# Context weights, inner bias and three own tiles moved from the start of the context stage into the last steps of the second attention

## The chip, the cores and the metric

The program runs on the 8 cores of one Trainium2 chip. Each core takes one batch entry and one quarter of its rows for the last part; there is no exchange between cores. The metric is the device time of the slowest core in microseconds (us). Engines are called PE (TensorE), DVE (VectorE), ACT (ScalarE), POOL (GpSimd) and SP (SyncE, which issues the transfers).

## The reference

Two decoder layers over x (2 x 2048 x 512), each an attention, a cross attention over 77 context rows and a feed-forward part, each on a layer norm and with a residual. What the change touches is the second layer's attention (its end) and its cross attention:

```python
def _L1_xattn_ref(encoder_hc, decoder_hq, w_sim, b_sim, W_qv, b_qv):
    w1, w2, w3 = (w_sim[:d], w_sim[d:2 * d], w_sim[2 * d:])
    Sim = (encoder_hc @ w1)[:, :, None] + (decoder_hq @ w2)[:, None, :] + einsum('bid,bjd->bij', encoder_hc * w3, decoder_hq) + b_sim[0]
    A = softmax(Sim, axis=2)
    hq_hat = einsum('bij,bjd->bid', A, decoder_hq)
    Batt = softmax(max(Sim, axis=2), axis=1)
    hc_bar = einsum('bi,bid->bd', Batt, encoder_hc)[:, None, :]
    hc_hat = broadcast_to(hc_bar, encoder_hc.shape)
    feats = concatenate([encoder_hc, hq_hat, encoder_hc * hq_hat, encoder_hc * hc_hat], axis=-1)
    return feats @ W_qv + b_qv
...
x = x + _L1_attn_ref(layernorm(x), ...)
x = x + _L1_xattn_ref(layernorm(x), ctx_1024, ...)
x = x + _L1_ffn_ref(layernorm(x), ...)
```

`encoder_hc` is the normalised x, `decoder_hq` the context.

## The kernel before

A tile is 128 rows of x; `TB` = 16 tiles. Every core works all 16 tiles up to the end of the second attention, and from there its `OWN` = 4 tiles, held in `own`. Operands of matmuls are split into a high and a low bf16 part (names ending in h and l), and three products stand for one f32 product.

**Second attention** (`l1_attention`). Each engine has a list of (lag, stage) pairs. `run_stages` goes through steps i = 0, 1, ... and in each step through the list in its written order, calling a stage with tile t = i - lag. So the order within a list sets the order of an engine's instructions, and the last steps, in which the early stages have run out of tiles, form a drain. Engines wait for each other by semaphores (`reached`, `freed`), each working strictly in its order. In the drain, tile 15 still passes: `turn_probs` (L1800), `attend` (L1811), `turn_a` (L1656), `high_a` and `low_a` (L1557, L1436), `out_projection` (L1745), `residual` on DVE (L1527, the new x), `new_statistics` (L1389), `new_scale` on POOL (L1327), `new_normalise` on ACT (L1563), `turn_new` (L1687), `high_new` (L1570), `low_new` (L1400), `similarity` (L1697, L1700) and `sim_tops` (L1406). `choose` on POOL (L1341, L1343) and `choose_last` on DVE (L1521) add up the core's own tiles with weights 0 or 1.

**Context stage** (`l1_context_and_ffn`), a block of its own: a barrier of all engines stands before it (DVE's first row there is L2050). Its order is written out call by call for each engine. It takes the own tiles through layer norm (`statistics`, `layernorm_scale`, `normalise`), transposition (`turn_xn` L2371, `high_xn`, `low_xn`), `similarity` (L2386, L2389), `tops`, `exponentials`, `divide` (L2098), `turn_probs` (L2441), `context_means` (L2450), `product`, `high_z`, `low_z`, `project_context` (L2465, L2469) and `project` (L2477). Beside that it makes `context_w1` (context times a weight, L2396), `inner_bias` (16 matmuls of one column each, L2415), and over all 16 tiles `weighted_sums` (L2425) and `mean` (L2434), out of which DVE scales weights that have come by DMA (`scaled_weights`, L2079); `project` needs these. After it come the inner projection and the experts.

## Time and profile before

| | |
|---|---|
| median of the runs | 1120.33 us |
| profiled execution, its own time | 1120.09 us |
| span of its slowest core (core 2) | 1118.2 us |
| PE / DVE / ACT / POOL busy | 88% / 68% / 58% / 33% of the span |
| last tile of the attention done (last L1406) | 932.35 us after the span's start |
| context stage begins (L2050) | 933.71 us |
| `project` begins (L2477) | 981.25 us |

The span runs from the first to the last instruction of the core; 1.9 us of the execution's time lie around it. The granted clock is TensorE's: 1.00 is 2.4 GHz, 0.50 is 1.2 GHz. A matmul of f32 operands appears as two records.

### The profile page before, as it was taken

What the parts mean: (1) busy time and instruction counts of PE and PEld (TensorE: products, weight loads), DVE (VectorE), ACT (ScalarE), POOL (GpSimd) and SP (SyncE); (2) the same over time, 40 slices, a digit from 0 to 9 for tenths busy, and PEclk for the clock granted to TensorE, in tenths of its full rate; (3) what the DMA queues carried; (4) which work ended last, traced back from release to release, by engine and by line L of the source; (5) the groups of instructions that cost most, each with busy time, mean ns of one, the idle gap of its engine ahead of it and who ended that gap; (6) DMA issues with size and microseconds to landing.
All of it is one profiled execution on the core that took longest, in us unless ns stands there. A gap on an engine that the chain in (4) does not pass through costs nothing. (4 is left out here: it accounts for less than half of the span.)

```text
span 1118.2 us, 24935 instructions; the slowest of 8 cores (1107.5 to 1118.2 us)
## 1 busy us (share of the span) xinstructions
PE 980.1 (88%) x9640; PEld 662.1 (59%) x9707; DVE 759.1 (68%) x1565; ACT 648.2 (58%) x1422; POOL 363.4 (33%) x635
## 2 busy tenths in 40 slices
PE   4999976899989847989869999999999867999996
PEld 2454434666656524434447777787777743677885
DVE  4435425579999736799837888888888854455653
ACT  3334227767666737988957657666665523127763
POOL 2433422113334215788730122322322223142000
PEclk9999997899999979999989999999999977799999
DMA  8501700000000060000020000100000005013551
GB/s 273 147 2 54 247 0 2 1 1 2 1 2 2 2 182 17 1 1 1 1 82 2 2 2 3 40 3 2 2 2 2 2 1 183 32 39 132 193 161 44
DMA packets 13454, 52.24 MB, mean 47 GB/s; under 512 B 2635, under 2 KB 2891, under 8 KB 10008
## 3 DMA queue, kind: packets, MB, share of 16 engines
q1 hardware_dynamic: 12904, 47.49, 13.1%
q10 hardware_dynamic: 432, 3.15, 0.9%
q8 instruction: 78, 1.28, 0.4%
q14 instruction: 40, 0.33, 0.1%
HBM read 49.58 MB, written 1.05 MB: 45 GB/s over the span
## 5 line engine op out<-in xcount | busy, mean ns | idle before, releaser
L643 ACT ACTIVATE x_probs<-x_banks,x_ntop 128x77 f32<-128x77 f32 x256 | 79.1, 334 | 22.2 <-DVE x_ntop L525 22.2
L1105 PE MATMUL f_banks<-store_first,f_qxT 128*128 128x512 bf16 x125 | 40.9, 409 | 24.5 <-ACT f_qxT L1041 24.4
L1115 PE MATMUL f_banks<-store_store,f_qhT 128*128 128x512 bf16 x248 | 57.3, 379 | 2.7 <-DVE all_x L1026 1.5
L2154 DVE TENSOR_TENSOR store_store<-store_store 128x1024 bf16<-128x1024 f32 x30 | 37.2, 1241 | 27.8 <-ACT store_store L2239 27.6
L990 DVE SCALAR_TENSOR_TENSOR f_hid<-f_banks,store_scale,f_b 128x512 f32<-128x512 f32 x64 | 45.3, 745 | 14.5 <-DMA f_b<-in_b_f 8.8
L643 ACT ACTIVATION_READ_ACCUMULATOR x_probs<-x_banks,x_ntop 128x1 f32 x256 | 55.1, 215 | 0.0
L1753 PE MATMUL a_banks<-a_xh,store_wh 128*128 128x128 bf16 x512 | 50.7, 223 | 3.2 <-ACT a_v L1615 1.8
L2523 PE MATMUL l_banks<-all_x,store_store 128*128 128x256 bf16 x384 | 47.6, 274 | 4.2 <-DVE all_x L2217 3.2
L1753 PE MATMUL a_banks<-a_xl,store_wh 128*128 128x128 bf16 x512 | 50.6, 222 | 0.0
L1753 PE MATMUL a_banks<-a_xh,store_wl 128*128 128x128 bf16 x512 | 50.4, 222 | 0.0
L346 PE MATMUL a_banks<-a_wh,a_xl 128*128 128x512 bf16 x191 | 50.0, 384 | 0.0
L346 PE MATMUL a_banks<-a_wh,a_xh 128*128 128x512 bf16 x186 | 49.4, 385 | 0.4
L346 PE MATMUL a_banks<-a_wl,a_xh 128*128 128x512 bf16 x187 | 49.1, 381 | 0.3
L997 DVE TENSOR_REDUCE f_ah<-f_hid 128x1 f32<-128x2048 f32 x16 | 36.6, 2285 | 16.1 <-ACT f_hid L1053 15.8
L471 POOL TENSOR_TENSOR x_var_eps<-x_mv,all_eps 128x1 f32<-128x1 f32 x16 | 3.0, 190 | 134.8 <-DVE x_mv L503 134.8
L663 ACT COPY x_pT<-x_banks 77x512 f32<-77x512 f32 x64 | 35.1, 584 | 20.3 <-PE x_banks L744 20.3
L733 PE MATMUL x_banks<-l_keys,x_qT 128*128 128x308 f32 x128 | 45.0, 439 | 0.0
L1053 ACT ACTIVATE f_hid<-f_hid 128x2048 f32<-128x2048 f32 x16 | 30.6, 1910 | 24.0 <-DVE f_hid L990 24.0
L235 DVE TENSOR_SCALAR l_q_hat<-a_banks,a_rnorm 128x512 f32<-128x512 f32 x16 | 12.0, 751 | 47.4 <-POOL a_rnorm L206 47.4
L1115 PEld LDWEIGHTS f_banks<-store_store,f_qhT 128*128 128x128 bf16 x256 | 24.9, 98 | 32.3 <-DVE all_x L1026 1.6
L744 PE MATMUL x_banks<-all_ident,x_probs 128*77 128x128 f32 x256 | 39.2, 287 | 4.6 <-DVE x_probs L536 4.6
L2523 PEld LDWEIGHTS l_banks<-all_x,store_store 128*128 128x128 bf16 x384 | 37.4, 98 | 9.9 <-DVE all_x L2217 4.0
(402 smaller groups left out, 2929.9 us busy)
## 6 DMA issues: line engine op xcount, KB each, us to landing
store_store<-in_w_f SPq DMA_DIRECT2D x32, 512.0 KB, 3.8
store_store<-in_w_f SPq DMA_DIRECT2D x8, 1024.0 KB, 16.0
all_x<-in_x SPq DMA_DIRECT2D x16, 256.0 KB, 3.9
store_store<-in_w_x SPq DMA_DIRECT2D x4, 1024.0 KB, 8.9
store_store<-in_w_a ACTq DMA_DIRECT2D x3, 1024.0 KB, 11.3
store_store<-in_w_x0q SPq DMA_DIRECT2D x1, 1024.0 KB, 8.1
store_store<-in_w_x0k SPq DMA_DIRECT2D x1, 1024.0 KB, 10.6
store_store<-in_w_x0v SPq DMA_DIRECT2D x1, 1024.0 KB, 13.0
```

The source lines that it names most:

```text
L346: mm = nc.tensor.matmul(bank, s[:, p, c, :], half[:, j, c, :], start=n + c == 0, stop=n == 2 and c == DC - 1)
L643: e = nc.scalar.activation(probs[:, p, h], psS(j)[:, n], ACT.Exp, bias=ntop[:, p, h:h + 1], accum_out=total[:, p, h:h + 1])
L663: nc.scalar.copy(pT[:, g % 2].rearrange("k n t -> k (n t)"), psP(g)).then_inc(pT_ready, 1)
L733: nc.tensor.matmul(psS(j), qT[:, p, j, :], x0.keys[:, j].rearrange("p (n k) -> p n k", n=HC), start=False, stop=True).then_inc(scores, 1)
L744: mm = nc.tensor.transpose(psP(g)[:, n * P:(n + 1) * P], probs[:, p, g * HC + n, :], ident[:])
L990: nc.vector.scalar_tensor_tensor(out=hid[:, p, cols], in0=psH(n), scalar=ffn.scale[:, t:t + 1], in1=b1[:, cols], op0=ALU.mult, op1=ALU.add ...
L997: nc.vector.tensor_reduce(ah[:, p, 0:1], hid[:, p], AX_X, ALU.max, apply_absolute_value=True).then_inc(toph_ready, 1)
L1105: mm = nc.tensor.matmul(psH(n), qxT[:, p, c, :], ffn.up(c)[:, n * D:(n + 1) * D], start=c == 0, stop=c == DC - 1)
L1115: mm = nc.tensor.matmul(psY, qhT[:, p, c, :], ffn.down(c), start=c == 0, stop=c == FC - 1)
L1753: mm = nc.tensor.matmul(bank[:, j * P:(j + 1) * P], w[:, weight, c, j * P:(j + 1) * P], s[:, p, c, :], start=n + c == 0, stop=n == 2 and c ...
L2154: nc.vector.tensor_tensor(wl[:, r].rearrange("p w c t -> p (w c t)"), raw[:, r], wh[:, r].rearrange("p w c t -> p (w c t)"), ALU.subtract) ...
L2523: mm = nc.tensor.matmul(psE(j), w[:, r, 1, j], s[:, g % 2], start=f == 0 and n == 0, stop=f == FC - 1 and n == 2, skip_group_check=True)
```

## The change

Four things of the context stage go to the drain of the attention. `context_w1` stands on PE in step 19, ahead of `turn_probs` of tile 15. `inner_bias` stands on PE in step 20, ahead of `turn_a` of tile 15. Of the own tiles 0, 1 and 2 the statistics, scale, normalisation, transposition and split (`own_tile`) stand at the ends of the lists in steps 19, 20 and 21; they use PSUM bank 1 alone and weight rooms that are no longer needed. The matching copies (`keep_context`, DVE's `inner_bias`) go with them. The context stage then begins with `similarity` of own tile 0; only own tile 3 (`LEFT`) is normalised there, and the calls of each engine are written in another order. Number and shapes of instructions stay as they were.

```diff
+        def own_tile(stage):
+            return lambda t, p: stage(t % OWN, p) if TB - OWN <= t < TB - 1 else None
...
+            def own_statistics(k, p):
+                dve.wait_ge(chosen, TB - OWN + k + 1)
+                nc.vector.bn_stats(own_stats[:, p, :], own[:, k]).then_inc(own_stats_done, 1)
...
+            def low_own(k, p):
+                reached(dve, own_high, k)
+                flat = "p c t -> p (c t)"
+                nc.vector.tensor_tensor(late.own_l[:, k].rearrange(flat), psOwn, late.own_h[:, k].rearrange(flat),
+                                        ALU.subtract).then_inc(own_low, 1)
...
             run_stages(dve, [(4, shift), (3, read_memory(0)), (5, low_a), (6, finish(choose_last)), (6, new_statistics),
+                             (7, own_tile(own_statistics)),
...
-                             (5, once(common_row)), (10, each(low_inner))])
+                             (5, once(common_row)), (10, each(low_inner)),
+                             (5, finish(inner_bias)), (7, own_tile(low_own))])
...
+            def own_normalise(k, p):
+                reached(act, own_rs_ready, k, 4, 4)
+                nc.scalar.activation(late.own_n[k // 2][:, k % 2], own[:, k], ACT.Identity, scale=own_rs[:, p, 1:2],
+                                     bias=own_rs[:, p, 3:4]).then_inc(own_ready, 1)
+            def high_own(k, p):
+                reached(act, ownT_psum, k)
+                nc.scalar.copy(late.own_h[:, k].rearrange(flat), psOwn).then_inc(own_high, 1)
...
-                             (9, each(high_inner))])
+                             (9, each(high_inner)),
+                             (7, own_tile(own_normalise)), (7, own_tile(high_own)), (4, finish(keep_context))])
...
+            def turn_own(k, p):
+                reached(pe, own_ready, k)
+                pe.wait_ge(v_ready, TB)
+                own_freed(pe, own_low, k, back=1)
+                for c in range(DC):
+                    mm = nc.tensor.transpose(psOwn[:, c * P:(c + 1) * P], late.own_n[k // 2][:, k % 2, c * P:(c + 1) * P], ident[:])
+                mm.then_inc(ownT_psum, 1)
+            def context_w1():
+                pe.wait_ge(m_ready, TB * 2 * HC)
+                pe.wait_ge(late.w1_in, 16)
+                for c in range(DC):
+                    mm = nc.tensor.matmul(psW, late.ctxT[:, c], late.raw_w[:, c], start=c == 0, stop=c == DC - 1)
+                mm.then_inc(late.cw_psum, 1)
+            def inner_bias():
+                pe.wait_ge(m_ready, TB * 2 * HC)
+                pe.wait_ge(late.inner_in, 16)
+                for j in range(DC):
+                    for c in range(DC):
+                        mm = nc.tensor.matmul(psBias[:, j:j + 1], late.raw_inner[:, c, j * P:(j + 1) * P],
+                                              late.norm[:, 1, c:c + 1], start=c == 0, stop=c == DC - 1)
...
-            run_stages(pe, [(5, once(common_row)), (3, turn_sk), (3, read_memory(0)), (5, turn_a), (2, queries), (4, turn_probs), (3, sum_update(0)),
+            run_stages(pe, [(5, once(common_row)), (3, turn_sk), (3, read_memory(0)), (5, finish(inner_bias)), (5, turn_a), (2, queries),
+                            (4, finish(context_w1)), (4, turn_probs), (3, sum_update(0)),
...
-                            (6, turn_new), (5, out_projection), (3, sum_update(1)), (3, local_scores)])
+                            (6, turn_new), (5, out_projection), (3, sum_update(1)), (3, local_scores),
+                            (7, own_tile(turn_own))])
...
             def project_context(k, p):

-                if k == 0:
-                    pe.wait_ge(late.cw_kept, 1)
                 if k == 1:
-                    pe.wait_ge(late.bias_ready, 1)
+                    pe.wait_ge(hc_ready, 1)
...
+            similarity(0, 0)
             turn_tops()
-            context_w1(0)
             spread_peak()
...
```

The order of instructions on PE in the drain, from the transposition of a of tile 14 (L1656) to that of tile 15 (L1656 again), before. L1800 is `turn_probs`, L1811 `attend`, L1687 `turn_new`, L1745 `out_projection`:

```order
L1656 MATMUL a_banks<-all_ident,a_a 128x128 x4
L1800 MATMUL a_banks<-all_ident,store_store 128x128 x8
L1697 MATMUL a_banks<-store_parts,store_first_rows 128x77
L1700 MATMUL a_banks<-store_gh,store_store 128x77 x8
L1700 MATMUL a_banks<-store_gl,store_store 128x77 x4
L1811 MATMUL a_banks<-store_store 64x66 x16
L1687 MATMUL a_banks<-all_ident,all_x 128x128 x4
L1745 MATMUL a_banks<-store_wh,a_ah 128x512 x4
L1745 MATMUL a_banks<-store_wh,a_al 128x512 x4
L1745 MATMUL a_banks<-store_wl,a_ah 128x512 x4
L1656 MATMUL a_banks<-all_ident,a_a 128x128 x4
```

The same stretch with the change, from the row behind that first transposition on (lines have moved: L1787 is `context_w1`, L1897 `turn_probs`, L1842 `out_projection`, L1779 `turn_own`, L1796 `inner_bias`):

```order
L1787 MATMUL a_banks<-store_store,store_ctxT 77x512 x4
L1897 MATMUL a_banks<-all_ident,store_store 128x128 x8
L1767 MATMUL a_banks<-store_parts,store_first_rows 128x77
L1770 MATMUL a_banks<-store_gh,store_store 128x77 x8
L1770 MATMUL a_banks<-store_gl,store_store 128x77 x4
L1908 MATMUL a_banks<-store_store 64x66 x16
L1757 MATMUL a_banks<-all_ident,all_x 128x128 x4
L1842 MATMUL a_banks<-store_wh,a_ah 128x512 x4
L1842 MATMUL a_banks<-store_wh,a_al 128x512 x4
L1842 MATMUL a_banks<-store_wl,a_ah 128x512 x4
L1779 MATMUL a_banks<-all_ident,store_wh 128x128 x4
L1796 MATMUL a_banks<-store_norm,store_store 128x1 x16
```

`context_w1` now stands ahead of `turn_probs` of tile 15, and `turn_own` and `inner_bias` between `out_projection` of tile 14 and `turn_a` of tile 15, which is the next row.

The last rows of DVE's list before, from `low_new` of tile 14 on (L1527 `residual` of tile 15, L1521 `choose_last`, L1389 `new_statistics`):

```order
L1400 TENSOR_TENSOR store_store<-a_banks,store_store 128x512
L1527 TENSOR_TENSOR all_x<-a_banks,all_x 128x512
L1521 SCALAR_TENSOR_TENSOR all_own<-all_x,store_mine,all_own 128x512
L1389 BN_STATS a_new_stats<-all_x 128x6
L62 COPY all_carried<-all_minus_half 128x1
L1393 BN_AGGR a_new_mv<-a_new_stats 128x2
L1406 TENSOR_REDUCE store_ntop<-a_banks 128x1
L1400 TENSOR_TENSOR store_store<-a_banks,store_store 128x512
L1406 TENSOR_REDUCE store_ntop<-a_banks 128x1
```

The same with the change (L1578 `residual`, L1444 `inner_bias`, L1438 `low_own`, L1572 `choose_last`, L1419 `new_statistics`, L1428 `own_statistics`):

```order
L1451 TENSOR_TENSOR store_store<-a_banks,store_store 128x512
L1578 TENSOR_TENSOR all_x<-a_banks,all_x 128x512
L1444 TENSOR_TENSOR store_inner_bias<-a_banks,store_attn_bias 128x4
L1438 TENSOR_TENSOR store_wl<-a_banks,store_wh 128x512
L1572 SCALAR_TENSOR_TENSOR all_own<-all_x,store_mine,all_own 128x512
L1419 BN_STATS a_new_stats<-all_x 128x6
L62 COPY all_carried<-all_minus_half 128x1
L1423 BN_AGGR a_new_mv<-a_new_stats 128x2
L1428 BN_STATS store_store<-all_own 128x6
L62 COPY all_carried<-all_minus_half 128x1
L1432 BN_AGGR store_store<-store_store 128x2
L1457 TENSOR_REDUCE store_ntop<-a_banks 128x1
```

`low_own` of own tile 1 stands between `residual` of tile 15 and `new_statistics` of tile 15; behind this piece another `low_own` (tile 2) stands ahead of the last `sim_tops`.

The first rows of PE in the context stage before (L2403 and L2408 find the peak, L2422 and L2425 are `weighted_sums`):

```order
L2403 MATMUL l_banks<-all_ident,l_col 1x128
L2396 MATMUL l_banks<-store_store,store_ctxT 77x512
L2408 MATMUL l_banks<-l_col,all_ones 128x1
L2396 MATMUL l_banks<-store_store,store_ctxT 77x512 x3
L2371 MATMUL l_banks<-all_ident,l_own_n 128x128 x8
L2422 MATMUL l_banks<-l_col,all_ones 128x1
L2425 MATMUL l_banks<-all_x,l_weights 32x512 x16
L2386 MATMUL l_banks<-store_parts,store_first_rows 128x77
L2389 MATMUL l_banks<-store_gh,store_wh 128x77 x4
L2389 MATMUL l_banks<-store_gh,store_wl 128x77 x4
L2389 MATMUL l_banks<-store_gl,store_wh 128x77 x4
```

The same with the change (L2467 and L2470 `similarity`, L2505 `turn_probs`, L2514 `context_means`):

```order
L2467 MATMUL l_banks<-store_parts,store_first_rows 128x77
L2470 MATMUL l_banks<-store_gh,store_wh 128x77 x4
L2470 MATMUL l_banks<-store_gh,store_wl 128x77 x4
L2470 MATMUL l_banks<-store_gl,store_wh 128x77 x4
L2476 MATMUL l_banks<-all_ident,l_col 1x128
L2481 MATMUL l_banks<-l_col,all_ones 128x1
L2505 MATMUL l_banks<-all_ident,l_probs 77x128
L2467 MATMUL l_banks<-store_parts,store_first_rows 128x77
L2470 MATMUL l_banks<-store_gh,store_wh 128x77 x4
L2470 MATMUL l_banks<-store_gh,store_wl 128x77 x4
L2470 MATMUL l_banks<-store_gl,store_wh 128x77 x4
L2514 MATMUL l_banks<-l_pT,l_ctx_rows 128x128 x4
```

`similarity` of own tile 0 is now first, two tiles' similarities stand ahead of `weighted_sums`, and `context_w1`, three `turn_xn` and `inner_bias` are gone from here.

## Rows read from the trace of the kernel before

**Rows 1.** Spans and mean granted clock by core: the slowest core.
```profile
core 2: 1118.2 us, clock 0.949
```

**Rows 2.** Stretches of core 2: length, then busy time of each engine, clock, DMA.
```profile
904.00:910.00 6.00, 5.69 (x58) 5.32 (x60) 1.65 (x7) 2.15 (x5) 1.14 (x4) 0.53 0.00 0
...
929.00:941.00 12.00, 8.97 (x29) 3.75 (x29) 4.67 (x17) 2.92 (x5) 3.99 (x15) 0.53 0.40 131
941.00:952.00 11.00, 9.61 (x108) 6.38 (x106) 5.26 (x14) 5.38 (x13) 5.22 (x7) 1.00 0.99 379
952.00:967.00 15.00, 13.66 (x62) 10.71 (x64) 6.03 (x13) 3.31 (x10) 4.75 (x4) 0.57 0.04 16
```

**Rows 3.** Timeline of PE, drain: start, duration, line, records, idle before.
```profile
900.21 0.66 PE L1656 MATMUL a_banks<-all_ident,a_a 128*128 128x128 f32 x4
904.25 1.97 PE L1800 MATMUL a_banks<-all_ident,store_store 128*128 128x128 f32 x8 [3.39 <-ACT store_store L1620]
...
912.32 0.60 PE L1656 MATMUL a_banks<-all_ident,a_a 128*128 128x128 f32 x4
...
918.46 1.11 PE L1687 MATMUL a_banks<-all_ident,all_x 128*128 128x128 f32 x4 [5.05 <-ACT all_x L1563]
...
928.76 1.12 PE L1687 MATMUL a_banks<-all_ident,all_x 128*128 128x128 f32 x4 [4.25 <-ACT all_x L1563]
931.28 0.25 PE L1697 MATMUL a_banks<-store_parts,store_first_rows 96*128 96x77 bf16 x1 [1.40 <-DVE store_store L1400]
```

**Rows 4.** Timeline of DVE, drain and first row of the context stage.
```profile
899.34 1.25 DVE L1486 TENSOR_TENSOR store_memory<-a_banks,store_memory 32x132 f32<-32x132 f32 x4
...
913.58 0.69 DVE L1436 TENSOR_TENSOR a_al<-a_banks,a_ah 128x512 bf16<-128x512 f32 x1 [0.36 <-ACT a_ah L1557]
...
930.53 0.69 DVE L1400 TENSOR_TENSOR store_store<-a_banks,store_store 128x512 bf16<-128x512 f32 x1 [3.98 <-ACT store_store L1570]
...
933.71 0.17 DVE L2050 TENSOR_REDUCE l_col<-store_ntop 128x1 f32<-128x16 f32 x1 [1.13 <-PEq L87]
```

**Rows 5.** Timeline of POOL, drain: end of choosing tile 14.
```profile
914.97 1.26 POOL L1343 TENSOR_TENSOR all_own<-all_own,a_picked 128x512 f32<-128x512 f32 x1
```

**Rows 6.** Timeline of ACT, drain: tile 15 normalised and its high part.
```profile
927.90 0.81 ACT L1563 ACTIVATE all_x<-all_x,a_new_rs 128x512 f32<-128x512 f32 x1 [7.71 <-POOL a_new_rs L1327]
929.92 0.58 ACT L1570 CAST store_store<-a_banks 128x512 bf16<-128x512 f32 x1 [1.21 <-PE a_banks L1687]
```

**Rows 7.** Timeline of PE, context stage.
```profile
934.11 1.91 PE L2396 MATMUL l_banks<-store_store,store_ctxT 128*77 128x512 f32 x2
...
940.99 1.04 PE L2371 MATMUL l_banks<-all_ident,l_own_n 128*128 128x128 f32 x8
...
942.07 3.64 PE L2425 MATMUL l_banks<-all_x,l_weights 128*32 128x512 f32 x32
945.64 0.21 PE L2386 MATMUL l_banks<-store_parts,store_first_rows 96*128 96x77 bf16 x1
...
949.78 1.13 PE L2450 MATMUL l_banks<-l_pT,l_ctx_rows 77*128 77x128 f32 x8
...
955.35 6.83 PE L2415 MATMUL l_banks<-store_norm,store_store 128*128 128x1 f32 x32
...
974.35 1.02 PE L2465 MATMUL l_banks<-store_wide,l_pT 77*128 77x512 f32 x2
...
977.80 1.02 PE L2465 MATMUL l_banks<-store_wide,l_pT 77*128 77x512 f32 x2
...
981.25 0.38 PE L2477 MATMUL l_banks<-store_wh 128*128 128x512 bf16 x1
```

**Rows 8.** Timeline of DVE, context stage: probabilities of two tiles, first scaled weight.
```profile
947.25 0.56 DVE L2098 TENSOR_SCALAR l_probs<-l_expo,l_inv 128x77 f32<-128x77 f32 x1
...
949.23 0.26 DVE L2098 TENSOR_SCALAR l_probs<-l_expo,l_inv 128x77 f32<-128x77 f32 x1
...
951.02 0.75 DVE L2079 SCALAR_TENSOR_TENSOR all_x<-store_store,l_hc 128x512 f32<-128x512 f32 x1 [0.82 <-DMA store_store<-in_w_x]
```

More of the change, by code:

```diff
@@ L1984, in whole_xn @@
             def whole_xn(k, p):
[L1986 removed]
+                if k == LEFT:
+                    pool.wait_ge(xl_ready, 1)
                 own_freed(pool, z_ready, k)
@@ L2170, in _ @@
             peak()
[L2171 removed]
+            statistics()
+            tops(0, 0)
             top_of_all()
[L2173 removed]
+            aggregate()
+            divide(0, 0)
             minus_peak()
[L2175 to L2183 removed]
             tops(1, 1)
             divide(1, 1)
[L2186 to L2188 removed]
+            low_xn()
+            inverse_sum()
             product(0, 0)
@@ L2192, in _ @@
             low_z(0, 0)
-            scaled_weights(1)
             product(1, 1)
@@ L2196, in _ @@
             divide(3, 1)
-            inner_bias()
             low_z(1, 1)
+            keep_means()
+            scaled_weights(0)
+            product(2, 0)
+            scaled_weights(1)
+            low_z(2, 0)
             low_scaled_weights(0)
-            product(2, 0)
+            product(3, 1)
             low_scaled_weights(1)
-            low_z(2, 0)
             scaled_weights(2)
-            product(3, 1)
             low_z(3, 1)
+            scaled_weights(3)
             low_scaled_weights(2)
-            scaled_weights(3)
             low_scaled_weights(3)
@@ L2536, in last_projection @@
                 mm.then_inc(n_psum, 1)
+            similarity(0, 0)
             turn_tops()
-            context_w1(0)
             spread_peak()
-            for c in range(1, DC):
-                context_w1(c)
-            turn_xn(0, 0)
-            turn_xn(1, 1)
-            weighted_sums()
-            similarity(0, 0)
-            turn_xn(2, 0)
+            turn_probs(0, 0)
             similarity(1, 1)
-            turn_xn(3, 1)
-            mean()
-            turn_probs(0, 0)
-            similarity(2, 0)
             context_means(0, 0)
             turn_probs(1, 1)
+            turn_xn()
+            weighted_sums()
+            similarity(2, 0)
+            context_means(1, 1)
+            turn_probs(2, 0)
             similarity(3, 1)
-            context_means(1, 1)
-            inner_bias()
-            turn_probs(2, 0)
             project_context(0, 0)
+            mean()
+            turn_probs(3, 1)
             context_means(2, 0)
             project_context(1, 1)
-            turn_probs(3, 1)
             context_means(3, 1)
```

188 lines of the change are left out of this document (93 added, 95 removed).

## The prediction, made before the change was run

> **What bounds the kernel now.** I began with the spans of the cores: core 2 is the slowest [rows 1], and the profiled execution took 1120.09 us with it. So the sum is made on core 2, against 1120.09; the median of the runs shown, 1120.33, is 0.24 us more. Then the stretches, to see where PE is idle or held at its lower clock: from 904 to 910, from 929 to 941 and from 952 to 967 the granted clock is near 0.5, between them 1.00 [rows 2]. The timelines tell why. In the drain PE waits 3.39 us for the exponentials of tile 15, 5.05 us for the normalised tile 14 and 4.25 us for tile 15, and comes out of each at half rate: eight records of L1800 take 1.97 us, four of L1687 1.11 [rows 3]. One tile goes through all engines there and nobody has other work. In the context stage PE is busy nearly all the time, so there PE's work and its clock set the end: L2396 runs from 934.11 to 940.99, 6.9 us, and L2415 takes 6.83 us, both at the lower level [rows 2, 7]. The stage takes 981.25 - 933.71 = 47.5 us up to `project` [rows 4, 7]. What lies behind `project` keeps its instructions and order, and shifts as a whole.
>
> **The drain, part by part.** *`context_w1`* is 6.9 us at half clock, about 3.4 at the upper level (estimate: half). It can start when the transposition ends at 900.87 and the memory has been added up at 900.59 [rows 3, 4], and the wait that it fills lasts 3.39 us [rows 3]. So it costs nothing, and the wait in front of the fall of the clock is gone: `turn_probs` and what follows up to `out_projection` of tile 14 should run at the upper level, about 1 us less on L1800 alone and 2.2 us less by the start of that projection (at most half of the 5.7 us between 904.25 and 909.95).
>
> *`inner_bias`* is 3.4 us at the upper level. It stands ahead of `turn_a` of tile 15, which began at 912.32 [rows 3]; with 2.2 us won and 0.5 for `turn_own` it would begin at about 914.2. So `low_a` moves from 913.58 to about 915.5 [rows 4]. Behind `low_a` on DVE are the statistics of tile 14, and POOL, ACT and PE wait for those. Before, POOL was held by the choosing of tile 14 until 916.23 [rows 5]; now the statistics come last, and the chain L1327, L1563, L1687 starts about 0.8 us later than before. If the clock does not rise, `inner_bias` takes 6.8 and nothing is won ahead of it: then it is about 6.2 us. If the tile were not delayed at all, it would be 2.2 us less than before. I take +0.8, since the rows around 904 have the same engine at work without a pause before it.
>
> *Own tile 1.* On DVE `inner_bias` and `low_own` stand between `residual` of tile 15 and its statistics. `low_own` waits for `turn_own` (about 0.55 at the upper level, half of 1.11), the copy on ACT (0.58) and takes 0.69 itself [rows 3, 4, 6]; that makes 1.85 us behind the projection where 0.73 was: +1.1 us for everything behind it (POOL's scale, ACT, PE's last `turn_new`).
>
> *Own tile 2.* On PE `turn_own` now stands ahead of the last `similarity`. ACT normalises the own tile only behind the high part of tile 15, 0.81 us, and the transposition takes 1.1 at half clock [rows 3, 6]; `similarity`, which waited 0.75 us from the end of that high part for the low part, waits 1.95. The last `sim_tops` is then queued behind `low_own`. Together +1.4 us. Statistics of the own tiles on DVE and their scale on POOL lie in waits there (3.98 and 7.71 us [rows 4, 6]) and cost nothing; own tile 0 lies in front of `inner_bias` and is in the sum above.
>
> So the stage begins 0.8 + 1.1 + 1.4 = **3.3 us later**, bounds 0.3 (-2.2 for the first) and 8.7 (6.2 for it).
>
> **The context stage.** T is its start, PE at the lower clock as before.
> - Opening. From `similarity` of tile 0 to the first `context_means` it was 945.64 to 949.78, 4.1 us [rows 7]. I take the same: the transpositions between are gone, but PE is at half rate, and on ACT the exponentials of all means are queued ahead of the copy of the probabilities. Then `context_means` 1.9 (twice 1.13, less the overlap), a `turn_probs` 0.4 and the one `turn_xn` left, 1.1: `weighted_sums` begins at T + 7.5. POOL's whole tiles need no wait now.
> - `weighted_sums`: 3.6 us at the upper level [rows 7], 7.1 at the lower. PE had worked from 934 to about 941, 7 us, before the clock rose [rows 2]; I let it rise at T + 13, near the end of these sums, and take 6.5: T + 14.0.
> - Tile 2's `similarity`, top, exponentials, probabilities: 945.64 to 947.81, 2.2 us for tile 0 before [rows 7, 8]. `low_z` of tile 0 is queued behind them on DVE, 0.7: `project_context` of tile 0 begins at T + 16.9.
> - From there PE is the bound. One `project_context` takes 977.80 - 974.35 = 3.45 us [rows 7], four 13.8; two `context_means` 2.2; `mean`, eight one-column records, and a transposition 1.1 (a quarter of 6.83, halved for the clock, and 0.25). Sum 17.1: **`project` at T + 34.0**.
>
> A wait is new: `project_context` of tile 1 waits for `keep_means` (hc_ready), and all of PE's later work is queued behind it. `mean` ends at about T + 21.5, DVE copies four columns, and PE comes there at T + 22.5 behind `turn_probs` and `context_means`. It costs nothing unless DVE is over 0.9 us late. Bounds of the stage: T + 30.6 when the clock is up from T + 7.5, T + 39 when it rises at T + 23, or T + 53 when it does not rise before `project`.
>
> Two of the probabilities' scalings show what POOL does to DVE: 0.56 us at 947.25 and 0.26 at 949.23 [rows 8]; my 2.2 us hold the longer one. The Trainium skill (SBUF — State Buffer, Terms) says that VectorE and GpSimd share a port pair, and that the one that comes late fully blocks. By that rule an opening in which POOL adds from the first moment slows DVE's scalings, and the trace agrees: 0.56 beside a POOL addition, 0.26 without. By the shorter row the 2.2 us would be 1.9.
>
> **The sum.** 47.5 - 34.0 = 13.5 us less in the stage, 3.3 more in the drain, net 10.2. 1120.09 - 10.2 = 1109.9, and with 0.24 for the median 1110.
>
> **The rivals.**
> 1. *The clock rises late in the stage.* From T to T + 17 PE has short work in pieces, and in the stretch from 952 to 967 it stayed at 0.57 though it was busy 13.66 of 15 us, 6.83 of these with one-column matmuls [rows 2, 7]; what it does there is no sure way up. If the clock comes only 6 us into `project_context`, at T + 23, I add 0.6 for the sums, 1.4 for the pieces up to `project_context` and 3 for the six microseconds at half rate: T + 39, **1115**. For it: the opening is transpositions, 77-column and one-column work. Against: `weighted_sums` is dense, and at 941 the clock had risen after such work.
> 2. *The drain costs nothing.* The upper clock lasts in the drain and rises early in the stage: 0.3 in the drain, T + 31: **1104**. Against it are the two waits of 4 to 5 us for ACT, which stay.
> 3. *A transfer takes PE's place.* The last of the two weights for `scaled_weights` came at 951.02, T + 17.3, and DVE waited 0.82 us for it [rows 8]. Now it is wanted only at about T + 22, so there are some 4.5 us of room. The change also frees SP of its wait for `context_w1`, so the 1 MB of the next weight is issued ahead of time and competes. If it came 10 us later, `project` would wait: **1115**. Against: the same bytes in the same order.
> 4. *Slower than before.* The clock falls in the drain, where 4 us of waiting still follow `inner_bias`, and does not come back in the stage until behind `project`. Price: 17.1 us of PE's work at double price and 2 ahead of it (T + 53), and the drain's 8.7 in place of 3.3: 1110 + 19 + 5.4 = **1134**. It decides from a loss of 10.2 us on: with the drain as I have it the clock would have to stay down for 20 us longer, to T + 34. The longest stretch at the lower level in these rows is 15 us, and over six of it were one-column work which now lies elsewhere.
>
> **How the numbers follow.** Forecast 1110 (own range 1106 to 1114): 0.55. Rival 1: 0.20. Rival 2: 0.11. Rival 3: 0.07. Rival 4 and mishaps like it: 0.07. The range runs from 1103 (rival 2) to 1119 (rival 1 with 4 of the 5.4 us by which the drain's upper bound is dearer), and takes in the first four. Faster by over 2% (below 1097.9; about what a measurement of this kernel can tell from no change) needs 22 us, more than rival 2 has: 0.04. Slower by over 2% (above 1142.7): 0.02. Within: 0.94.
>
> **What would show it.** In the profile after: `context_w1` (L1787) in the former wait of PE, ending with the exponentials, and `turn_probs` behind it at about 1.0 us; L1796 3.4 us long, with `turn_a` some 2 us later than before; the last `sim_tops` 3 us later than 932.35; the clock at about 0.5 up to T + 13 and 1.00 from there; `project` at T + 34. I am wrong if L1796 takes 6.8 us, if the clock is low during `project_context`, or if PE in the stage waits for DVE or a transfer instead of working.

## The result and the profile after

The changed kernel takes **1110.57 us** (median) against 1120.33 of the kernel before on the same chip: ratio **0.991**, 95% interval 0.9892 to 0.9927. Forecast were 1110, range 1103 to 1119. The profiled execution took 1109.29 us. All times and ratios here leave out executions in which the cores of a die ran slower at a lower clock; experiment 11 has only two others and so no interval.

The slowest core is now core 6; before it was core 2 [rows 1]. Core and span:

```profile
core 6: 1107.5 us, clock 0.955
core 7: 1100.5 us, clock 0.959
```

To compare cores I cut the span of each at four rows of its timelines: `turn_a` of tile 14 on PE, the last `sim_tops` on DVE (between them: the drain), the first DVE row of the context stage, and `project` on PE (between these: the stage). What lies behind `project` takes 135.7 to 137.0 us on every core of every kernel here. Microseconds, cores 0 to 7:

| | drain | mean | stage | mean |
|---|---|---|---|---|
| before | 32.2 28.7 32.1 28.7 31.6 28.7 32.4 28.7 | 30.4 | 45.2 46.7 47.5 47.0 45.4 45.0 48.5 48.1 | 46.7 |
| after | 37.1 35.4 37.1 37.1 37.1 35.4 35.4 37.1 | 36.5 | 32.1 32.2 32.1 32.8 32.1 32.2 32.3 30.5 | 32.0 |

So as a mean over the cores the stage gave back 14.6 us and the drain took 6.1 of them. From slowest core to slowest core it is 15.2 less in the stage (47.5 to 32.3), 3.3 more in the drain (32.1 to 35.4) and 1.4 us by which core 6 came later to `turn_a` of tile 14: 10.5 of the 10.7 us between the two spans.

The drain on PE of core 6, to be laid beside [rows 3] (start, duration, records, idle time before): L1787 is `context_w1`, L1897 `turn_probs` of tile 15, L1796 `inner_bias`, L1726 `turn_a` of tile 15, L1757 the last two `turn_new`, L1767 the last `similarity`.

```profile
902.07 3.61 PE L1787 MATMUL a_banks<-store_store,store_ctxT 128*77 128x512 f32 x8
905.63 1.09 PE L1897 MATMUL a_banks<-all_ident,store_store 128*128 128x128 f32 x8
...
911.84 4.07 PE L1796 MATMUL a_banks<-store_norm,store_store 128*128 128x1 f32 x32
915.77 1.09 PE L1726 MATMUL a_banks<-all_ident,a_a 128*128 128x128 f32 x4
...
921.44 1.11 PE L1757 MATMUL a_banks<-all_ident,all_x 128*128 128x128 f32 x4 [3.73 <-ACT all_x L1616]
...
932.12 1.11 PE L1757 MATMUL a_banks<-all_ident,all_x 128*128 128x128 f32 x4 [4.74 <-ACT all_x L1616]
...
935.53 0.27 PE L1767 MATMUL a_banks<-store_parts,store_first_rows 96*128 96x77 bf16 x1
```

`context_w1` fills the former wait to the end, `turn_probs` starts without idle time and runs at the upper level. `inner_bias` begins so too, but takes 4.07 us, and the four records of `turn_a` behind it take 1.09 where the tile before took 0.66. (On the other seven cores the block took 4.16 to 4.73 us.) The stretches of the same core show the clock (length, busy time of PE, PEld, DVE, ACT, POOL, then the granted clock; compare [rows 2]):

```profile
906.00:912.00 6.00, 5.97 (x75) 4.37 (x73) 3.83 (x10) 3.18 (x5) 2.22 (x8) 1.00 0.01 3
912.00:916.00 4.00, 4.00 (x33) 4.00 (x33) 0.98 (x2) 1.07 (x2) 2.84 (x2) 0.86 0.00 0
916.00:924.00 8.00, 4.26 (x25) 2.89 (x25) 3.17 (x9) 2.70 (x4) 2.22 (x8) 0.50 0.00 0
...
938.00:950.00 12.00, 9.53 (x65) 6.60 (x69) 4.70 (x15) 3.35 (x10) 7.12 (x11) 0.54 0.79 239
950.00:971.00 21.00, 20.69 (x134) 11.46 (x127) 12.26 (x22) 8.47 (x17) 5.79 (x5) 1.00 0.40 149
```

From 912 to 916 PE is busy without a gap, with one-column matmuls, and yet the clock falls; it is at 0.50 when the statistics' chain goes through, and again in the stage's opening.

DVE of core 6, for [rows 4]: `low_a` of tile 15, and the first row of the stage.

```profile
917.51 0.69 DVE L1487 TENSOR_TENSOR a_al<-a_banks,a_ah 128x512 bf16<-128x512 f32 x1 [4.17 <-ACT a_ah L1610]
...
938.41 0.17 DVE L2156 TENSOR_REDUCE l_col<-store_ntop 128x1 f32<-128x16 f32 x1 [1.18 <-PEq L87]
```

The stage on PE, for [rows 7]: first `context_means`, `weighted_sums`, first `project_context`, `mean`, last `project_context`, `project`.

```profile
943.61 2.08 PE L2514 MATMUL l_banks<-l_pT,l_ctx_rows 77*128 77x128 f32 x8 [1.58 <-DMA l_ctx_rows<-in_ctx_rows]
...
946.90 4.65 PE L2489 MATMUL l_banks<-all_x,l_weights 128*32 128x512 f32 x32
...
954.07 1.10 PE L2527 MATMUL l_banks<-store_wide,l_pT 77*128 77x512 f32 x2
...
957.59 0.95 PE L2498 MATMUL l_banks<-l_col,all_x 128*128 128x1 f32 x8
...
967.24 1.02 PE L2527 MATMUL l_banks<-store_wide,l_pT 77*128 77x512 f32 x2
...
970.70 0.38 PE L2539 MATMUL l_banks<-store_wh 128*128 128x512 bf16 x1
```

Behind 954.07 there is no idle time of PE; at 943.61 there is one that was not in the prediction, a transfer. Cores 1, 3, 5 and 6 have this wait (1.34 to 1.72 us), the others none, and yet the stages of the four (32.2 to 32.8) are hardly longer than those of cores 0, 2 and 4 (32.1): there `weighted_sums` begins earlier, at T + 7.1, but takes 5.9 us and ends at T + 13.0, as on core 6.

One more row of the kernel before, of core 1, belongs here: `turn_probs` of tile 15, which on core 2 came out of the same wait at half rate (1.97 us, [rows 3]).

```profile
899.02 1.09 PE L1800 MATMUL a_banks<-all_ident,store_store 128*128 128x128 f32 x8 [3.38 <-ACT store_store L1620]
```

On cores 1, 3, 5 and 7 of before `turn_probs` ran at the upper level behind the same wait, and these are the four drains of 28.7. The prediction was worked on core 2, which had lost it.

### The profile page after: what moved, and what is told of

It is laid out like the page before. It is cut to its first block and busy times, and to the rows that moved or that the text cites. A ratio compares the mean times of both kernels' runs of the same rounds, so it can differ in the third digit from the quotient of the medians.

```text
span 1107.5 us, 25000 instructions; the slowest of 8 cores (1100.5 to 1107.5 us)
## 1 busy us (share of the span) xinstructions
PE 976.1 (88%) x9707; PEld 656.5 (59%) x9707; DVE 760.2 (69%) x1565; ACT 649.0 (59%) x1422; POOL 364.7 (33%) x635
## 5 line engine op out<-in xcount | busy, mean ns | idle before, releaser
L2255 DVE TENSOR_TENSOR store_store<-store_store 128x1024 bf16<-128x1024 f32 x30 | 37.2, 1240 | 27.9 <-ACT store_store L2333 27.8
L990 DVE SCALAR_TENSOR_TENSOR f_hid<-f_banks,store_scale,f_b 128x512 f32<-128x512 f32 x64 | 45.4, 746 | 13.3 <-DMA f_b<-in_b_f 8.5
L1053 ACT ACTIVATE f_hid<-f_hid 128x2048 f32<-128x2048 f32 x16 | 30.6, 1910 | 23.0 <-DVE f_hid L990 23.0
```

Of the source, the lines that this page charges most:

```text
L990: nc.vector.scalar_tensor_tensor(out=hid[:, p, cols], in0=psH(n), scalar=ffn.scale[:, t:t + 1], in1=b1[:, cols], op0=ALU.mult, op1=ALU.add ...
L2255: nc.vector.tensor_tensor(wl[:, r].rearrange("p w c t -> p (w c t)"), raw[:, r], wh[:, r].rearrange("p w c t -> p (w c t)"), ALU.subtract) ...
```

## The experiments

Theory: in the drain the two late additions lie on the chain of the last tiles, `inner_bias` in front of `turn_a` (and it takes the clock down), the own tiles in front of tile 15's statistics and last similarity; in the stage PE's work and clock set the end. Rivals: the drain is longer because of `context_w1` or the clock alone; the stage's gain is the two weights' alone.

**1. `inner_bias` elsewhere.**

```diff
- (3, read_memory(0)), (5, finish(inner_bias)), (5, turn_a), ...
+ (3, read_memory(0)), (5, turn_a), ... (7, similarity), (5, finish(inner_bias)), (4, attend)
```

> Drain means here: from the transposition of a of tile 14 to the last sim_tops (35.4 to 37.1 us on the cores of the changed kernel, 28.7 to 32.4 before); stage means: from the first row of the context stage to project (30.5 to 32.8 and 45.1 to 48.5). This kernel is the changed one with inner_bias on PE moved from ahead of turn_a of tile 15 to behind the similarity of tile 13. Theory: inner_bias ahead of turn_a holds back the split of a and, queued behind it on DVE, the statistics of tile 14, by the 3.8 us between the end of choosing on POOL (915.3) and those statistics (919.1 on core 6). Then the drain falls by 3.3 to 3.8 us to 32 to 33.5, the stage stays, and the time is 1107 to 1108. Rival: the own tiles' stages lengthen the drain and inner_bias only fills a wait: drain and time stay within 0.7 us of the changed kernel (1110.9).

Measured: 1106.65 us, ratio 0.9852 (0.983 to 0.9874); the drain 31.4 us on all cores, stages 31.5 to 32.1 (one 34.7). On PE of core 6 `turn_a` now stands ahead:

```profile
907.19 0.60 PE L1726 MATMUL a_banks<-all_ident,a_a 128*128 128x128 f32 x4
...
908.11 3.70 PE L1796 MATMUL a_banks<-store_norm,store_store 128*128 128x1 f32 x32
```

The place of one block was worth 4 to 5.7 us of drain, more than the 3.3 to 3.8 expected; the theory holds. From `turn_a` to `turn_new` of tile 14 it is now 15.9 us on every core, as on the four cores of before that kept the clock, where the changed kernel has 19.9 to 20.5.

**2. Own tiles one step earlier.** All lags of `own_tile` go from 7 to 6, and `low_own` of the tile before (lag 7) to right behind the statistics.

```diff
-  (7, own_tile(own_statistics)), ... (5, finish(inner_bias)), (7, own_tile(low_own))])
+  (6, own_tile(own_statistics)), (7, own_tile(low_own)), ... (5, finish(inner_bias))])
```

> The changed kernel with the own tiles' statistics, scale, normalisation, transposition and copy one step earlier, and low_own on DVE behind the statistics of the new tile, so that nothing of the own tiles stands ahead of choose_last, of the last statistics or of the last similarity. Theory: these three places cost 1.1 and 1.4 us in the drain, so it falls by about 2.5 us to 33 to 34.6, and the time to about 1108.5. Rival: the own tiles lie in waits wherever they stand: drain unchanged within 0.5 us, 1110.9.

Measured: 1106.76, ratio 0.9857 (0.9836 to 0.9878); drains 31.3 to 31.4 (one 33.2). More than expected, and the rows of PE on core 6 show where part of it comes from: the clock outlasts `inner_bias`, in its old place. It does so on all eight cores (3.63 or 3.64 us, `turn_a` behind it at the upper level); why it does here and not in the changed kernel, no run shows.

```profile
910.41 3.63 PE L1796 MATMUL a_banks<-store_norm,store_store 128*128 128x1 f32 x32
913.90 0.63 PE L1726 MATMUL a_banks<-all_ident,a_a 128*128 128x128 f32 x4
```

**3. Both.** The two diffs together.

> Both moves. Theory (two separate delays on one chain): the drain falls by their sum, 6 us, to 29 to 31 us, and the time to about 1105. Rival (the chain has other work ready to take over, choosing on POOL above all): the drain falls by no more than the better of the two, to 32 us or more, and the time to 1107.

Measured: 1105.72, ratio 0.9849 (0.9823 to 0.9876); drains 28.3 to 30.1, at the theory's numbers or below. The drain is as short as before on four cores with all of the change's work in it. The gains do not simply add, though: as a mean over the cores the single moves took 5.1 and 4.9 us off the drain, both together 7.3, so some of the same delay went with either. The time can't be told from that of the single moves: the latest cores set it, and with stages of 31.0 to 34.1 us these differ from core to core.

**4. The wait of the kernel before, filled.** Before, with four unused matmuls of the shape of `context_w1` ahead of `turn_probs` of tile 15; nothing is moved.

```diff
+ for c in range(DC):
+     nc.tensor.matmul(ps[0:K, 6], late.ctxT[:, c], late.raw_w[:, c], start=c == 0, stop=c == DC - 1)
```

> The kernel before, with four added matmuls of context_w1's shape in PE's wait of 3.4 us ahead of turn_probs of tile 15; their result is not used. Theory: filling that wait keeps the granted clock up behind it, which cost four of the eight cores about 3.3 us (drains 31.6 to 32.4 against 28.7 to 28.8 on the others): all eight drains become 28.7 to 29.0, turn_probs takes 1.1 us everywhere, and as the slowest cores are among the four the time falls by 2 to 3 us to about 1118. Rival: the clock falls for another reason (load of the die, time of the run): still some cores with drains of 32 and turn_probs of 2.0 us, time 1120 to 1121.

Measured: drains 28.5 to 29.1 on all eight cores, 1119.29 us (1121.91 for the kernel before beside it), ratio 0.998 (0.9965 to 0.9996). The stages are 45.0 to 50.6, with a mean of 47.4 where it was 46.7, so about half of the drain's mean gain of 1.6 us is lost again there. What lengthened them was not looked for. On core 2 the fill (L1708) and `turn_probs` behind it:

```profile
903.40 3.60 PE L1708 MATMUL a_banks<-store_store,store_ctxT 128*77 128x512 f32 x8
906.94 1.09 PE L1807 MATMUL a_banks<-all_ident,store_store 128*128 128x128 f32 x8
```

So `context_w1` itself is no cost of the drain: its work there keeps the clock up on the cores that lost it.

**5. `ctx_rows` first.** On top of 3.

```diff
+ sp.dma_start(ctx_rows[:], d["ctx_rows"]).then_inc(rows_in, 16)
  sp.dma_start(bias[:], d["b_x1"]).then_inc(bias_in, 16)
- sp.dma_start(ctx_rows[:], d["ctx_rows"]).then_inc(rows_in, 16)
```

> The kernel with both moves of the drain (inner_bias behind the last similarity, own tiles one step earlier), and in SP's list of the context stage the transfer of ctx_rows now stands ahead of the 256 KB of the bias. There PE waited 1.16 us (1.58 in the changed kernel) for ctx_rows ahead of the first context_means. Theory, that this wait sits on the path of the opening because PE's list is strict: ctx_rows lands about 1 us earlier, the wait falls under 0.3 us, the stage goes from 31.5 to 30.4-31.0 us on the undisturbed cores, the time 0.5 to 1 us under that of the kernel with both moves (1106.7). Rival, that the opening waits for the clock anyway and the sums only start earlier at half rate: the wait goes, but the stage stays at 31.3-31.6 us, since weighted_sums take longer.

Measured: 1104.46, ratio 0.9854 (0.9829 to 0.9879), no difference from 0.9849. PE's wait was 1.16 to 2.89 us on four cores of kernel 3 and is 0.29 to 0.54 on three now; stages 31.0 to 31.8, where they were 31.0 to 34.1. The wait is real, and without it the long stages are gone; a stage below 31 does not come of it. Where kernel 3 had no wait or a short one, the stage stays, as the rival said.

**6. PE's last two long waits filled.** On top of 3, 4 and 15 unused 128x512 matmuls ahead of `turn_new` of tiles 14 and 15.

```diff
+ pe.wait_ge(a_ready, TB)
+ for c in range(n[t - TB + 2]):
+     nc.tensor.matmul(ps[:, 3], wh[:, WO, 0, 0:P], wh[:, WO, c % DC, :], start=True, stop=True)
- (6, turn_new), (5, out_projection)
+ (6, fill([4, 15])), (6, turn_new), (5, out_projection)
```

> The kernel with both moves, and in front of the last two turn_new (tiles 14 and 15) 4 and 15 unused matmuls of 128x512 bf16 into a free bank, 0.22 us each at the upper level, so 0.9 and 3.3 us in waits of 1.1 and 3.8 us. Nothing is computed with them. Theory, that PE's idleness in these waits takes the clock down and that the tail of the drain and the opening of the stage pay for it: the granted clock stays at 1.00 from turn_new of tile 14 to the start of the stage, out_projection of tile 15 takes 1.03 us per four records and not 1.23-1.5, the drain loses 1 to 2 us (28.3-30.1 to 27-28.5), and the stage's opening runs at the upper level in its first 2 us at least, stage 29-31 us. Rival, that the clock falls whatever fills the waits, since DVE, ACT and POOL set the tail: drain 28-30.5, clock under 0.9 at the start of the stage, stage 31-32.

Measured: **1101.56 us, ratio 0.9833** (0.9812 to 0.9854); drains 27.6 to 27.9 on all cores, stages 31.0 to 31.8. PE (fills are L1807) and stretches of core 0:

```profile
909.83 1.56 PE L1807 MATMUL a_banks<-store_wh 128*128 128x512 bf16 x4
...
916.33 3.40 PE L1807 MATMUL a_banks<-store_wh 128*128 128x512 bf16 x15
920.30 0.66 PE L1757 MATMUL a_banks<-all_ident,all_x 128*128 128x128 f32 x4 [0.57 <-ACT all_x L1616]
```

```profile
914.00:920.00 6.00, 5.72 (x40) 2.91 (x37) 3.05 (x8) 1.16 (x2) 1.12 (x4) 1.00 0.00 0
920.00:926.00 6.00, 2.52 (x31) 1.83 (x31) 2.20 (x8) 1.05 (x4) 1.25 (x2) 0.82 0.07 8
926.00:932.00 6.00, 5.84 (x35) 5.05 (x39) 2.08 (x8) 3.09 (x10) 4.72 (x7) 0.50 0.95 331
```

The drain's part held: the drain lost 0.7 to 2.2 us, and with the longer wait filled the clock is at 1.00 from 914 to 920. The stage's part fell, its numbers are the rival's: with 2.5 of 6 us busy from 920 on, the clock is at 0.50 again when the stage opens. (The first fill, behind `inner_bias`, lost the clock on the way: 1.56 us for four records, where four of `out_projection` take 1.03 at the upper level and 1.91 at the lower.)

**7. 5 and 6 together.**

> Both moves, the fills of the waits, and ctx_rows first. Theory, that the gains add: the drain of the filled kernel (27-28.5 us), and a stage 0.5 to 1 us shorter than there: 28.5-30.5 us; time 1102-1105. Rival, that with the clock up the DMA of ctx_rows is no more the last to come (probabilities and their copy are): stage as in the filled kernel within 0.3 us.

Measured: 1101.93, ratio 0.9837 (0.9815 to 0.9858); drains 27.6 to 27.9, stages 31.1 to 31.6. The rival holds: nothing is added.

**8. `inner_bias` back in the stage**, the rest as changed.

```diff
  project_context(0, 0)
  mean()
+ inner_bias()
  turn_probs(3, 1)
```

> The changed kernel with one part undone: inner_bias is back in the context stage, on PE behind project_context of tile 0 and ahead of mean, its copy on DVE behind keep_means. Before, in the stage, its 32 one-column records took 6.83 us and the granted clock was at 0.57 around them; in the drain of the changed kernel they take 4.07 and the clock falls during them. Theory A, that its length there came from the clock that the sparse work ahead of it had left at the lower level: here dense work at 1.00 stands before it, it takes 3.4-4.1 us, the stage goes from 32.3 to 35.5-37 us, and the drain to 31-32 as when it stood behind the last similarity; time 1108-1111, as in the changed kernel. Theory B, that one-column work itself takes the clock down: it takes 4-5 us, project_context behind it starts at about half rate, and the stage is 38-42 us; time 1112-1115.

In the kernel that ran, the block stands behind `mean` and not ahead of it.

Measured: 1112.84, ratio 0.9929 (0.9905 to 0.9954); drains 31.1 to 31.4, stages 37.8 to 40.7 (mean 39.7). PE and stretches of core 4: `mean`, `inner_bias`, then `context_means` and `project_context` of tiles 1 and 2.

```profile
953.23 0.95 PE L2514 MATMUL l_banks<-l_col,all_x 128*128 128x1 f32 x8
954.04 3.71 PE L2495 MATMUL l_banks<-store_norm,store_store 128*128 128x1 f32 x32
...
957.77 1.48 PE L2530 MATMUL l_banks<-l_pT,l_ctx_rows 77*128 77x128 f32 x8
959.03 1.91 PE L2544 MATMUL l_banks<-store_wide,l_pT 77*128 77x512 f32 x2
...
965.47 1.06 PE L2530 MATMUL l_banks<-l_pT,l_ctx_rows 77*128 77x128 f32 x8
```

```profile
948.00:954.00 6.00, 5.64 (x42) 3.60 (x41) 4.01 (x9) 2.60 (x8) 2.44 (x2) 1.00 1.00 387
954.00:960.00 6.00, 6.00 (x45) 5.48 (x45) 1.72 (x5) 0.88 (x2) 0.00 (x0) 0.85 0.06 22
960.00:966.00 6.00, 5.78 (x18) 2.40 (x18) 1.92 (x3) 1.24 (x2) 0.00 (x0) 0.58 0.00 0
```

Stage and time are theory B's: behind dense work at 1.00, with no wait of PE for another engine, one-column matmuls were followed by some seven us at the lower level on core 4. On cores 1, 4 and 6 the block itself still took 3.71, on the other five the clock fell inside it and it took 5.4 to 5.6. It costs 7.6 us of stage as a mean (39.7 - 32.0): 3.7 are its length at the upper level, about 4 come through the clock.

**9. The last gaps of the drain filled too.** On top of 6, six fills on each side of the last `similarity`.

```diff
- (7, similarity), (5, finish(inner_bias))
+ (7, fill([0, 6])), (7, similarity), (7, fill([0, 6])), (5, finish(inner_bias))
```

> The kernel with both moves and filled waits, and 6 unused matmuls (1.3 us at the upper level) more on each side of the last similarity, where PE waits 1.40 us for low_new and 1.45 us for the stage's first row. Nothing is computed with them. In the filled kernel the clock still stood at 0.50 in the stage's opening (window 926 to 932 of core 0), with 2.5 of 6 us busy ahead of it. Theory, that these two waits are what takes it down: the clock is 1.00 from the drain's end on, the opening up to weighted_sums takes about 5 us in place of 7.1, weighted_sums 3.6 in place of 4.86, the stage 28-29 us in place of 31.0-31.7, the time 1098-1100 (ratio about 0.981). Rival, that the opening's own short pieces take the clock down whatever came before: weighted_sums 4.3-4.9 as now, the stage 30.5-31.7, time 1101-1102.

Measured: 1104.88, ratio 0.9867 (0.9852 to 0.9882); drains 27.6 to 27.9, stages 30.3 to 30.6 on four cores and 33.0 to 33.2 on four. The opening on core 7, `turn_probs`, `context_means`, `weighted_sums`:

```profile
935.64 0.50 PE L2515 MATMUL l_banks<-all_ident,l_probs 128*77 128x128 f32 x1 [0.38 <-DVE l_probs L2209]
...
939.05 2.08 PE L2524 MATMUL l_banks<-l_pT,l_ctx_rows 77*128 77x128 f32 x8 [2.06 <-DMA l_ctx_rows<-in_ctx_rows]
...
942.34 5.27 PE L2499 MATMUL l_banks<-all_x,l_weights 128*32 128x512 f32 x32
```

Its stretches at the end of the drain and the start of the stage:

```profile
926.00:932.00 6.00, 5.32 (x38) 2.57 (x36) 1.88 (x6) 1.40 (x2) 1.11 (x4) 1.00 0.00 0
932.00:938.00 6.00, 3.04 (x33) 2.02 (x31) 2.21 (x12) 2.08 (x8) 3.56 (x8) 0.79 0.57 103
```

The clock was 1.00 to the end of the drain, and `turn_probs`, 2 us into the stage, ran at half rate (0.50; at the upper level 0.34 later on the same core) ahead of the wait for the transfer. The theory fell.

The fills have a price of their own, which is in neither the drain nor the stage. Behind the last `similarity` PE does not wait for work that comes to it but for the barrier, which it passes itself. The second six fills hold it up, and with it the stage:

```profile
931.11 1.46 PE L1807 MATMUL a_banks<-store_wh 128*128 128x512 bf16 x6
```

```profile
933.72 0.17 DVE L2166 TENSOR_REDUCE l_col<-store_ntop 128x1 f32<-128x16 f32 x1 [2.17 <-PEq L87]
```

From the last `sim_tops` to this first row it is 2.17 us on every core, 1.17 in experiment 6.

**10. The same with `ctx_rows` first** (the diff of 5).

> The kernel with all waits of the drain's tail filled, and in it ctx_rows ahead of the bias in SP's list. Without that the clock stood at 1.00 up to the stage, and PE then waited 2.06 us for ctx_rows ahead of context_means on core 7, came out at half rate, and four cores had a stage of 33 us, four of 30.4. Theory, that this wait took the clock and the gain: ctx_rows lands about 1 us earlier, the wait is under 1.2 us, all stages are 29-30.5 us, the time 1100-1102. Rival, that the short pieces of the opening take the clock down with or without the wait: stages of 30-33 us as before, weighted_sums 4.3-5.3 us, time 1102.5-1105.

Measured: 1102.91, ratio 0.9832 (0.9791 to 0.9873), not to be told from 6; stages 30.3 to 31.1 on all cores. On core 6:

```profile
938.00 2.08 PE L2524 MATMUL l_banks<-l_pT,l_ctx_rows 77*128 77x128 f32 x8 [0.49 <-DMA l_ctx_rows<-in_ctx_rows]
...
941.29 4.41 PE L2499 MATMUL l_banks<-all_x,l_weights 128*32 128x512 f32 x32
```

Each side is half right: the transfer made the stages of 33 us; but `weighted_sums` still take 4.41 here and do not come to 3.6, so the opening loses the clock without a long wait as well. The stage is 0.8 us shorter than in 6 as a mean (30.6 for 31.4), and the 1.0 us at the barrier takes that back; a fill that ends ahead of it was not tried.

**11. The two weights alone.** Before, with `context_w1` and `inner_bias` in the drain as in 1, all own tiles and the order of the stage as before.

```diff
+ (4, finish(context_w1)), (4, turn_probs), ... (7, similarity), (5, finish(inner_bias))
- context_w1(c), inner_bias(), keep_context()   # in the stage
```

> One part of the change alone: the kernel before, with context_w1 and inner_bias in the drain (context_w1 ahead of turn_probs of tile 15, inner_bias behind the similarity of step 20, where it cost least), and all four own tiles' normalisation left in the context stage as it was before. Theory, that the stage's gain of 14.6 us is that of the two weights (6.9 and 6.8 us of PE at the lower level) and the own tiles' share is small: stage 32-34.5 us, drain 28.7-30.5 (31.4 with the own tiles), time 1104-1107, at least as good as the changed kernel's 1110.9. Rival, that the opening needs the own tiles ready, because statistics, scale, normalisation and transposition pass through four engines one after the other there and PE's list is strict: without context_w1 PE has nothing to do meanwhile, the stage is 36-40 us, time 1108-1113.

Measured: 1112.32 and 1113.59 us; drains 28.6 to 29.1, stages 38.1 to 41.6. These are the rival's numbers or a little above them. The rows that cost, first of DVE (`scaled_weights`), then of PE (`similarity` of tile 3), core 3:

```profile
951.30 0.75 DVE L2107 SCALAR_TENSOR_TENSOR all_x<-store_store,l_hc 128x512 f32<-128x512 f32 x1 [1.42 <-DMA store_store<-in_w_x]
```

```profile
953.39 0.20 PE L2412 MATMUL l_banks<-store_parts,store_first_rows 96*128 96x77 bf16 x1 [2.57 <-ACT l_expo L2282]
```

In the old order of DVE the wait for a weight stands ahead of tile 3's top, which PE needs.

**12. The same with the scaling late**, as the changed kernel orders it on DVE and ACT.

```diff
- keep_means(), low_xn(3, 1), scaled_weights(0), product(0, 0), ...
+ keep_means(), low_xn(3, 1), product(0, 0), ... low_z(1, 1), scaled_weights(0), ...
```

> The two weights alone, as in the run before with the four own tiles left in the stage, and in the stage's lists of DVE and ACT scaled_weights moved behind the probabilities of tile 3, as the changed kernel has them. With the old order DVE waited 1.42 us for the weight of scaled_weights ahead of the top of tile 3, so PE waited 2.57 us for the exponentials, project_context of tile 0 began at half rate, and the stage took 38.1-41.6 us. Theory, that the transfer in the strict list of DVE was the dear part and the own tiles themselves cost little in the stage: stage 33-35.5 us, drain 28.7-29.0, time 1103-1107. Rival, that the own tiles cost it, by the 1.9 us wait for the first normalised tile and the low clock of the opening: stage 36.5-39 us, time 1107-1111.

Measured: 1109.05, ratio 0.9893 (0.9868 to 0.9918); drains 28.7 to 29.1, stages 37.8 to 38.0, the rival's numbers. PE of core 3, first own tile's transposition and `similarity` of tile 3:

```profile
936.03 1.12 PE L2397 MATMUL l_banks<-all_ident,l_own_n 128*128 128x128 f32 x4 [1.92 <-ACT l_own_n L2271]
...
950.81 0.20 PE L2412 MATMUL l_banks<-store_parts,store_first_rows 96*128 96x77 bf16 x1 [1.36 <-ACT l_expo L2282]
```

So, in this sequence, the stage's 14.6 us split into 8.8 for the two weights with the new order of the scaling (46.7 to 37.8) and 5.8 for the own tiles with the rest of the new order (37.8 to 32.0). The weights cost the drain nothing in this place (28.7 to 29.1); the own tiles cost it what 1, 2 and 3 show. Drain and stage together are 66.7 us here and 68.5 in the changed kernel: placed as in the change, the own tiles and `inner_bias` cost the drain more than the own tiles save in the stage, and with one of the two moved (experiments 1 and 2, 63.5 and 63.0) they pay.

## Why the prediction was right

- **`context_w1` is free in the wait.** Right: 3.61 us (3.4 said), `turn_probs` behind it at 1.09, `turn_a` of tile 15 14.19 us behind that of tile 14 where it was 12.11 (2 us later, as said). Experiment 4 shows the mechanism. The saving of 2.2 us is there too: 18.25 us from `turn_a` to `turn_new` of tile 14 on core 2, 15.9 in experiment 12, which has `context_w1` alone in front. But it was core 2's: four cores of before had nothing to save.
- **`inner_bias`.** The term that was mis-sized: 4.07 for 3.4, with the clock falling inside it. From `turn_a` to `turn_new` of tile 14 it became 1.6 us more (18.25 to 19.86) where the sum had 0.8, that is 3.0 for the block less the 2.2. Place and mechanism were right (experiment 1), and the 3.0 is what it costs where the clock outlasts it: 18.6 us in experiment 2, 15.6 in 3. The fall of the clock made it 3.9 on core 6 and up to 4.6 elsewhere.
- **Own tile 1:** 0.4 us from `turn_new` of tile 14 to that of 15 (10.30 to 10.68), 1.1 said. **Own tile 2:** 1.3 us from there to the last `sim_tops` (3.59 to 4.88), 1.4 said. The three make 3.3 on core 6, the number of the sum, with errors that cancel; as a mean over the cores the drain grew by 6.1, since half of them had been at 28.7. Laid against those four (9.65 and 3.13 us), experiment 1 shows the price of the two tiles with `inner_bias` out of their way: 0.9 and 1.75 (10.58 and 4.88).
- **The stage:** T + 32.3 for T + 34.0, T at 938.41. On core 6 the opening waited for `ctx_rows` (one of the prediction's own signs of being wrong, a wait of PE for a transfer), so `weighted_sums` began at T + 8.5 (7.5 said) and ended at T + 13.1 (14.0): of their 4.65 us, 2.1 were at the lower level (3.6 at the upper; each us below adds half a us), so the clock rose at about T + 10.6, not T + 13. `project_context` began at T + 15.7 (16.9), and from there it took 16.6 us (17.1) without a wait.
- **The rivals.** Late clock: no, it came earlier. Free drain: not as changed, but experiment 3 reaches it by order alone. Transfer: the weights were in time, a smaller one held up the opening of four cores; in the old order the weight would have bound (experiment 11). Slower: no; its condition, a stage at the lower clock, comes about in part when one-column work stands in front of `project_context` (experiment 8).

Some readings in it were wrong. Between the three stretches that it names, the clock of core 2 was not 1.00 throughout, but 0.53 from 916 to 922, as its own rows of L1687 show. By its own terms `turn_a` of tile 15 begins at 914.0 (912.32 - 2.2 + 0.5 + 3.4, it says 914.2), the first term is 6.4 if the clock does not rise (0.8 + 2.2 + 3.4, it says 6.2), and the stage's lower bound is T + 31.1 (7.5 + 3.6 + 2.9 + 17.1, it says 30.6). None of these moves the forecast by more than 0.2 us.

That the number came out right is in part luck: two things offset each other, 1.7 us more won in the stage than the sum had (15.2 for 13.5), and a slowest core that comes to the drain 1.4 us later, which the sum did not contain. What the prediction got wrong is the reading of the drain from one core; over all cores drain and stage together lost 8.6 us. The best orders found without added work are those of 1, 2, 3 and 5 (ratios 0.985 to 0.986, not told apart); with unused matmuls they are 6, 7 and 10 (0.9832 to 0.9837, intervals overlapping theirs). The intervals of 1, 2, 3, 5, 6, 7 and 10 lie below that of the changed kernel.

## What to carry to other kernels

Before a filled wait is credited with a clock that it keeps, look at that wait on every core: here behind the same 3.4 us four cores had lost the clock and four not. Work that fills a wait is free only where nothing of the last chain is queued behind it: `inner_bias` cost 4 to 5.7 us ahead of `turn_a` and nothing behind a `similarity` (experiments 1 and 12). Look at what stands behind a run of one-column matmuls: in front of dense work it cost 7.6 us here, twice its length at the upper level (experiment 8). And unused work behind an engine's last instruction ahead of a barrier can move the barrier itself (1.0 us in experiment 9).

## What the hardware showed that I had not expected

- The clock can fall though PE is busy without a gap, on one-column f32 matmuls: 0.86 from 912 to 916 after 1.00, then 0.50; and 0.85 and 0.58 in the twelve us around and behind the block in experiment 8, with PE busy 6.00 and 5.78 of 6 us. It need not fall inside the block: in experiment 2 the same 32 records and `turn_a` behind them ran at the upper level on all cores.
- The wait for the 154 KB of `ctx_rows` differs between cores of one execution: none to 2.89 us in experiment 3. In experiment 9 the four stages of 33 us are those that begin last (at 932.6 to 933.7, the others at 926.5 to 929.1), and in the changed kernel the four cores that wait are also the last (936.9 to 938.4, the others 933.2 to 935.7). Whether transfers of the other cores delay it was not tried.
- A small operation of DVE beside POOL: the scaling of the probabilities takes 0.26 us for tile 0 and 0.97 for tile 1, which starts while POOL adds. DVE, then POOL, of core 6 after:

```profile
940.37 0.26 DVE L2199 TENSOR_SCALAR l_probs<-l_expo,l_inv 128x77 f32<-128x77 f32 x1
...
942.98 0.97 DVE L2199 TENSOR_SCALAR l_probs<-l_expo,l_inv 128x77 f32<-128x77 f32 x1
```

```profile
942.63 2.49 POOL L2095 TENSOR_TENSOR all_own<-all_own,l_bias 128x512 f32<-128x512 f32 x2
```

  The first of POOL's two additions ends near 943.9 (half of 2.49 us on), and so does the scaling: 943.95. The Trainium skill (SBUF — State Buffer, Terms) says that DVE and GpSimd arbitrate for a shared port pair, which is held for the full instruction, and that the loser fully blocks. The trace agrees: the scaling ended within 0.1 us of POOL's addition. It cost more here than the 0.56 us of [rows 8].
